# Sixteen groups of a LoRA feed-forward kernel on TensorE, written out without a loop

## The chip, the cores and the metric

The kernel runs on one core of a Trainium2 chip. What counts is the device time of one execution in microseconds (us). Within a core several engines work side by side, each with its own stream of instructions: TensorE (PE) multiplies matrices, VectorE (DVE) and ScalarE (ACT) do element-wise work, SyncE (SP) issues most of the transfers. They wait for one another by semaphores. TensorE shows twice in a profile: PE is a matmul, PEld the load of the weights that precedes it. The rows marked PEldq are TensorE's control instructions: branches, register loads, waits.

## What is computed

128 sequences of 32 tokens with 512 features pass through two residual layers. The second one takes nearly all of the time that the change touches; for each sequence it picks one of 16 adapters:

```python
def lora_add(base, inp, A, B):
    Ab = A[layer_idx][lora_indices]
    Bb = B[layer_idx][lora_indices]
    t = jnp.einsum('bri,bni->bnr', Ab, inp)
    return base + jnp.einsum('bor,bnr->bno', Bb, t) * SCALE
gate = lora_add(jnp.einsum('bnh,fh->bnf', x, W_gate), x, A_gate, B_gate)
up = lora_add(jnp.einsum('bnh,fh->bnf', x, W_up), x, A_up, B_up)
act = jax.nn.silu(gate) * up
down = lora_add(jnp.einsum('bnf,hf->bnh', act, W_down), act, A_down, B_down)
```

Here the hidden size is 512, the inner size 1376 and the rank of an adapter 16. A small mixture of rank-8 experts follows (`post` below), and its result is added to the residual.

## The kernel before

The first 257 us prepare: weights are joined, sequences sorted by adapter, and the first layer is applied. Then 16 **groups** of 8 sequences (256 tokens) follow, one after the other, and this is the part that the change rewrites, on TensorE alone.

A group has 11 **blocks** of 128 columns of the inner size (the last has 96). Each number is kept as a high and a low part, so that a product takes three matmuls (high by high, high by low, low by high). In block f, `gate_up` forms gate and up in one PSUM bank, 12 matmuls each, and adds the adapters' part by `b` and `t`; ScalarE takes the silu, VectorE multiplies, both split the result into `act_hi` and `act_lo`; two blocks later `down` multiplies it with 12 matmuls. `lora_a` forms `t` of the next group near the end of a group, and `transpose_x1` brings the next group's input into place. `post(g-1, f)` finishes the group before, in small steps among the blocks.

Where a group of sequences needs two adapters at most, a shorter form is possible: one matmul with `b_mix` and `t_mix` in place of three, two in place of three in `lora_a`, narrower columns in `down`. Whether it is, is known only at run time: `is_pair` holds a flag for each group. Here all 16 groups take the short form.

TensorE's program before has the groups in a loop: `groups` calls `body` once for group 0, runs a loop of seven turns with two groups in each (L331), and calls it once more for group 15. `body` loads the flag (L799), tests it (L800), and the whole group stands behind the test twice, first in the short form and then in the long one. At the end of the short form an unconditional jump leads over the long one, some 520 matmuls with their weight loads. `lora_a` has a test of its own (L694, L695), with 16 matmuls in the short form and 24 in the long one, which is jumped over likewise.

VectorE and ScalarE have loops over the groups as well, which the change leaves alone, and so are SP's transfers.

Of the kernel before, what the change touches and what calls it, by code (L numbers as in the profile page):

```python
# [32 lines left out]
P = 128  # L33
# [7 lines left out]
FB = (F + P - 1) // P  # L41
# [5 lines left out]
GB, GT = 8, 8 * SEQ  # L47
NG = NB // GB
FH = [6, FB - 6]
FHC = [sum(FW[:6]), sum(FW[6:])]  # L50
DR = SPT * R
W2T = DR + W2C + DR
CW = DR + E1 * R1 + 1
HALF = (DR + W2C) // 2
# [69 lines left out]
def adaln_ffn_program(nc, d, out):  # L124
    ctx = ExitStack()
    with ctx:
# [32 lines left out]
        is_pair = Z.place("is_pair", [1, NG], I32)  # L159
# [56 lines left out]
        wu_hi = Y.place("wu_hi", [P, KC, F], F32R)  # L216
        wu_lo = Y.place("wu_lo", [P, KC, F], F32R)
# [26 lines left out]
        act_hi = [Y.place(f"act_hi{k}", [P, GT], F32R) for k in range(3)]  # L244
        act_lo = [Y.place(f"act_lo{k}", [P, GT], F32R) for k in range(3)]
        t_f = Region(nc, Y.at, top).place("t_f", [P, 2, GT], F32)
        sg = [Y.place(f"sg{k}", [P, GT], F32) for k in range(2)]
        t_hi = Y.place("t_hi", [P, 2, GT], F32R)
        t_lo = Y.place("t_lo", [P, 2, GT], F32R)
        assert Y.at >= y2 + 4 * F * 4  # L250
        xo = [Y.place("xo0", [P, 2, D], F32), xo1]
        xt_hi = Y.place("xt_hi", [P, KC, GT], F32R)
        xt_lo = Y.place("xt_lo", [P, KC, GT], F32R)
        b_mix = [Y.place(f"b_mix{k}", [P, 2, P], F32R) for k in range(2)]
        b_hi = [T2.place(f"b_hi{k}", [P, 2, P], F32R) for k in range(2)]
# [72 lines left out]
        def groups(eng, body):  # L328

            body(0, 0, 0, True, False)  # L330
            with eng.Fori(0, (NG - 2) // 2) as it:  # L331
                body(2 * it + 1, 1, it, False, False)
                body(2 * it + 2, 0, it + 1, False, False)
            body(NG - 1, 1, NG // 2 - 1, False, True)
# [229 lines left out]
        def _(pe):  # L564
            def three(dst, lhs, rhs, start, stop):

                pe.matmul(dst, lhs[0], rhs[0], start=start, stop=False)  # L567
                pe.matmul(dst, lhs[0], rhs[1], start=False, stop=False)  # L568
                return pe.matmul(dst, lhs[1], rhs[0], start=False, stop=stop)  # L569
# [113 lines left out]
            def transpose_x1(g, par, turn):  # L683
                pe.wait_ge(x1_loaded[par], 16 * GB * (turn + 1))
                wait(pe, out_ready, 2 * (g - 1) if not isinstance(g, int) or g > 1 else 0)
                for u in range(2):
                    for c in range(KC):
                        last = pe.transpose(m_bank[u][:, c * P:(c + 1) * P], xo[par][:, u, c * P:(c + 1) * P], ident[:, :])  # L688
                    last.then_inc(x1_transposed, 1)

            pair_reg, next_pair_reg = pe.alloc_register("pe_pair"), pe.alloc_register("pe_next_pair")

            def lora_a(g):
                pe.reg_load(next_pair_reg, is_pair[0:1, bass.ds(g, 1)])  # L694
                with pe.If_ne(next_pair_reg, 0):  # L695
                    lora_a_of(g, True)
                with pe.Else():
                    lora_a_of(g, False)

            def lora_a_of(g, pair):  # L700
                pe.wait_ge(xt_hi_ready, 2 * (g + 1))
                pe.wait_ge(xt_lo_ready, 2 * (g + 1))
                pe.wait_ge(agu_mixed, g + 1)
                pe.wait_ge(agu_lo_ready, g + 1)
                for q in range(2):
                    dst = m_bank[0][:, q * GT:(q + 1) * GT]
                    for c in range(KC):
                        lhs = [x[:, c * 2 + q, :, :].rearrange("p b r -> p (b r)") for x in (agu_hi, agu_lo)]
                        if pair:
                            pe.matmul(dst, lhs[0], xt_hi[:, c, :], start=(c == 0), stop=False)  # L710
                            last = pe.matmul(dst, lhs[0], xt_lo[:, c, :], start=False, stop=(c == KC - 1))  # L711
                        else:
                            last = three(dst, lhs, (xt_hi[:, c, :], xt_lo[:, c, :]), c == 0, c == KC - 1)
                last.then_inc(lora_a_done, 1)

            def gate_up(g, f, first, pair):
                w, cols = FW[f], slice(f * P, f * P + FW[f])
                dst = gu_bank[f % 2]
                if first and f == 0:
                    pe.wait_ge(stage_hi, ST_W)  # L720
                    pe.wait_ge(stage_lo, ST_W)
                if f != 1:
                    wait(pe, mul_done, g * FB + (f - 1 if f else 0))
                for q, weights in enumerate(((wg_hi, wg_lo), (wu_hi, wu_lo))):
                    part = dst[0:w, q * GT:(q + 1) * GT]
                    for c in range(KC):
                        three(part, [x[:, c, cols] for x in weights], (xt_hi[:, c, :], xt_lo[:, c, :]), c == 0, False)
                    if q == 0:
                        pe.wait_ge(b_hi_ready, g * FB + f + 1)
                        pe.wait_ge(b_lo_ready, g * FB + f + 1)  # L730
                        if f == 0:
                            pe.wait_ge(t_hi_ready, g + 1)
                            pe.wait_ge(t_mix_ready, g + 1)
                            pe.wait_ge(t_lo_ready, g + 1)
                    if pair:
                        last = pe.matmul(part, b_mix[f % 2][:, q, 0:w], t_mix[:, q, :], start=False, stop=True)  # L736
                    else:
                        last = three(part, (b_hi[f % 2][:, q, 0:w], b_lo[f % 2][:, q, 0:w]), (t_hi[:, q, :], t_lo[:, q, :]),
                                     False, True)
                last.then_inc(gu_done, 1)  # L740

            def down(g, f, first, pair, tiles=(0, 1)):
                w = FW[f]
                if first:
                    pe.wait_ge(stage_hi, ST_W + f + 1)
                    pe.wait_ge(stage_lo, ST_W + f + 1)
                pe.wait_ge(ad_hi_ready, g * FB + f + 1)
                pe.wait_ge(ad_lo_ready, g * FB + f + 1)
                pe.wait_ge(act_hi_ready, g * FB + f + 1)
                pe.wait_ge(act_lo_ready, g * FB + f + 1)  # L750
                if f == 0:
                    wait(pe, acc_added, 4 * g)
                    wait(pe, lp_copied, 2 * g)
                for u in tiles:
                    a_hi, a_lo = (x[f % 3][0:w, u * P:(u + 1) * P] for x in (act_hi, act_lo))
                    for lhs, table in ((a_hi, w2_hi), (a_hi, w2_lo), (a_lo, w2_hi)):
                        for h in range(2):

                            a, b = 0, HALF
                            if pair and u == h:  # L760
                                a, b = (DR // 2, HALF) if u == 0 else (0, HALF - DR // 2)
                            c0 = u * DR + h * HALF
                            last = pe.matmul(bank[2 * u + h][:, a:b], lhs, table[0:w, f, c0 + a:c0 + b],  # L763
                                             start=(f == 0 and table is w2_hi and lhs is a_hi),
                                             stop=(f == FB - 1 and lhs is a_lo))
                if 1 in tiles:
                    last.then_inc(down_done, 1)

            def post(h, at):

# [21 lines left out]
                            .then_inc(mix_done, 1)  # L792

            pe.wait_ge(order_ready, 6)
            transpose_x1(0, 0, 0)
            lora_a(0)

            def body(g, par, turn, first, last):
                pe.reg_load(pair_reg, is_pair[0:1, bass.ds(g, 1)])  # L799
                with pe.If_ne(pair_reg, 0):  # L800
                    blocks(g, par, turn, first, last, True)
                with pe.Else():
                    blocks(g, par, turn, first, last, False)

            def blocks(g, par, turn, first, last, pair):
                for f in range(FB):
                    gate_up(g, f, first, pair)
                    if not first:
                        post(g - 1, f)
                    if f >= 2:  # L810
                        if f == FB - 1 and not last:
                            transpose_x1(g + 1, 1 - par, turn + par)
                        down(g, f - 2, first, pair)
                down(g, FB - 2, first, pair, [0])
                if not last:
                    lora_a(g + 1)
                down(g, FB - 2, first, pair, [1])
                down(g, FB - 1, first, pair)

            groups(pe, body)  # L820
            for at in range(6):
                post(NG - 1, at)

# [712 lines left out]
```

## Time and profile before

| what | value |
|---|---|
| runs shown | 1275.01, 1269.92, 1275.01 us (median 1275.01) |
| span of the profiled execution, first to last instruction | 1276.1 us |
| PE busy | 1158.5 us (91%), 8252 matmuls |
| DVE busy | 626.8 us (49%) |
| ACT busy | 495.0 us (39%) |
| mean granted TensorE clock | 0.951 |

The profiled execution's span is 1.1 us above the median of the runs, so the two may be taken for one another. TensorE is the busy engine. In the chain of work that ended last, 85% of the span is TensorE's work, and the next item, 6%, is called "issue": time in which an engine waited for nothing that the profile shows.

### The profile page before, as it was taken

What the parts mean: (1) busy time and instruction counts of PE and PEld (TensorE: products, weight loads), DVE (VectorE), ACT (ScalarE), POOL (GpSimd) and SP (SyncE); (2) the same over time, 40 slices, a digit from 0 to 9 for tenths busy, and PEclk for the clock granted to TensorE, in tenths of its full rate; (3) what the DMA queues carried; (4) which work ended last, traced back from release to release, by engine and by line L of the source; (5) the groups of instructions that cost most, each with busy time, mean ns of one, the idle gap of its engine ahead of it and who ended that gap; (6) DMA issues with size and microseconds to landing.
All of it is one profiled execution on the core that took longest, in us unless ns stands there. A gap on an engine that the chain in (4) does not pass through costs nothing.

```text
span 1276.1 us, 26322 instructions
## 1 busy us (share of the span) xinstructions
PE 1158.5 (91%) x8252; PEld 1098.6 (86%) x8253; DVE 626.8 (49%) x1678; ACT 495.0 (39%) x1381; POOL 29.0 (2%) x21
## 2 busy tenths in 40 slices
PE   5999789599999799979997999799979997999997
PEld 4787568499999799979997989799979997999996
DVE  5564544556555445545444545444544454445453
ACT  3233112345444344434343434343434343434442
POOL 1000610000000000000000000000000000000000
PEclk9999899889999999989998989999989999999998
DMA  7330686542231313231313131313131313131310
GB/s 253 128 129 29 193 252 194 165 113 80 60 94 42 90 29 92 53 87 33 96 46 87 33 94 42 87 30 97 45 86 30 90 47 88 31 95 46 90 29 18
DMA packets 100183, 109.17 MB, mean 86 GB/s; under 512 B 18320, under 2 KB 71312, under 8 KB 99130
## 3 DMA queue, kind: packets, MB, share of 16 engines
q1 hardware_dynamic: 91946, 88.60, 25.2%
q10 hardware_dynamic: 6928, 12.76, 2.7%
q0 software_dynamic: 1152, 5.64, 1.5%
q8 instruction: 109, 1.79, 0.6%
q14 instruction: 48, 0.39, 0.1%
HBM read 86.04 MB, written 20.88 MB: 84 GB/s over the span
## 4 chain that ended last, share of the span: by engine, by line
PE 85%; issue 6%; DMA 3%; SPq 3%; DVE 2%; ACT 0%; ACTq 0%
PE bank L763 22%; PE bank L567 18%; PE bank L569 17%; PE bank L568 17%; PE bank L736 3%; PE bank L791 2%; DMA xs<-in_x 2%; PE bank L710 1%; PE bank L711 1%; PE bank L688 1%; DMA wd<-in_w_down 1%; SPq L493 1%; SPq L378 1%; PE bank L780 1%; DVE xl L1065 1%
## 5 line engine op out<-in xcount | busy, mean ns | idle before, releaser
L567 PE MATMUL bank<-xt_hi,wg_hi 128*128 128x256 f32 (+1 forms) x704 | 209.1, 297 | 60.6 <-issue 60.6
L1414 DVE TENSOR_TENSOR sg<-sg,bank 128x256 f32<-128x256 f32 (+1 forms) x176 | 73.9, 420 | 358.7 <-ACT sg L1022 358.6
L1022 ACT ACTIVATE sg<-bank 128x256 f32<-128x256 f32 (+1 forms) x176 | 67.5, 383 | 455.0 <-PE bank L736 454.9
L569 PE MATMUL bank<-xt_hi,wg_lo 128*128 128x256 f32 (+1 forms) x704 | 204.8, 291 | 0.0
L568 PE MATMUL bank<-xt_lo,wg_hi 128*128 128x256 f32 (+1 forms) x704 | 204.6, 291 | 0.0
L567 PE MATMUL bank<-xt_hi,wu_hi 128*128 128x256 f32 (+1 forms) x704 | 201.6, 286 | 0.0
L569 PE MATMUL bank<-xt_hi,wu_lo 128*128 128x256 f32 (+1 forms) x704 | 201.0, 286 | 0.0
L568 PE MATMUL bank<-xt_lo,wu_hi 128*128 128x256 f32 (+1 forms) x704 | 200.9, 285 | 0.0
L567 PEld LDWEIGHTS bank<-xt_hi,wg_hi 128*128 128x128 f32 (+1 forms) x704 | 138.0, 196 | 64.7 <-issue 64.0
L763 PE MATMUL bank<-w_hi,act_hi 128*128 128x274 f32 (+1 forms) x704 | 161.0, 310 | 0.0
L763 PE MATMUL bank<-w_lo,act_hi 128*128 128x274 f32 (+1 forms) x704 | 152.1, 297 | 0.0
L763 PE MATMUL bank<-w_hi,act_lo 128*128 128x274 f32 (+1 forms) x704 | 151.5, 297 | 0.0
L569 PEld LDWEIGHTS bank<-xt_hi,wg_lo 128*128 128x128 f32 (+1 forms) x704 | 138.3, 196 | 0.0
L568 PEld LDWEIGHTS bank<-xt_lo,wg_hi 128*128 128x128 f32 (+1 forms) x704 | 137.8, 196 | 0.0
L567 PEld LDWEIGHTS bank<-xt_hi,wu_hi 128*128 128x128 f32 (+1 forms) x704 | 135.8, 193 | 0.0
L568 PEld LDWEIGHTS bank<-xt_lo,wu_hi 128*128 128x128 f32 (+1 forms) x704 | 135.1, 192 | 0.0
L569 PEld LDWEIGHTS bank<-xt_hi,wu_lo 128*128 128x128 f32 (+1 forms) x704 | 134.8, 191 | 0.0
L763 PEld LDWEIGHTS bank<-w_hi,act_hi 128*128 128x128 f32 (+1 forms) x704 | 113.7, 190 | 7.2 <-issue 7.2
L763 PEld LDWEIGHTS bank<-w_lo,act_hi 128*128 128x128 f32 (+1 forms) x704 | 114.5, 190 | 0.0
L763 PEld LDWEIGHTS bank<-w_hi,act_lo 128*128 128x128 f32 (+1 forms) x704 | 114.3, 190 | 0.0
L736 PE MATMUL bank<-t_mix,b_mix 128*128 128x256 f32 (+1 forms) x352 | 101.0, 287 | 2.6 <-DVE b_lo L1065 2.1
L1065 DVE TENSOR_TENSOR act_lo<-sg,act_hi 128x256 fp32r<-128x256 f32 (+1 forms) x176 | 74.8, 425 | 38.5 <-ACT act_hi L828 38.5
(209 smaller groups left out, 1883.4 us busy)
## 6 DMA issues: line engine op xcount, KB each, us to landing
bst<-in_b_gu SPq DMA_DIRECT2D x128, 96.0 KB, 3.0
ad<-in_a_down SPq DMA_DIRECT2D x128, 88.0 KB, 2.2
bst<-in_b_gu SPq DMA_DIRECT2D x128, 76.0 KB, 2.7
xs<-in_x SPq DMA_DIRECT2D x136, 64.0 KB, 2.3
x_sorted<-x1o ACTq DMA_DIRECT2D x34, 256.0 KB, 2.5
agu<-in_a_gu SPq DMA_DIRECT2D x128, 64.0 KB, 1.9
xo<-x_sorted SPq DMA_DIRECT2D x128, 64.0 KB, 1.8
out<-xo SPq DMA_DIRECT2D x124, 64.0 KB, 1.6
```

The lines of the kernel that those rows point to most:

```text
L378: sp.dma_start(bst[h][j * R:(j + 1) * R, :, :], d["b_gu"][loras[j]][:, :, c0:c0 + FHC[h]])\
L493: sp.dma_start(xs[k][:, j, :, :], d["x"][b]).then_inc(xs_loaded[k], 16)
L567: pe.matmul(dst, lhs[0], rhs[0], start=start, stop=False)
L568: pe.matmul(dst, lhs[0], rhs[1], start=False, stop=False)
L569: return pe.matmul(dst, lhs[1], rhs[0], start=False, stop=stop)
L688: last = pe.transpose(m_bank[u][:, c * P:(c + 1) * P], xo[par][:, u, c * P:(c + 1) * P], ident[:, :])
L736: last = pe.matmul(part, b_mix[f % 2][:, q, 0:w], t_mix[:, q, :], start=False, stop=True)
L763: last = pe.matmul(bank[2 * u + h][:, a:b], lhs, table[0:w, f, c0 + a:c0 + b], start=(f == 0 and table is w2_hi and lhs is a_hi), stop=(f ...
L791: pe.matmul(m_bank[u][:, :], comb_t[:, u * P:(u + 1) * P], b2[:, u, LP:W2C], start=True, stop=True)\
L1022: act.activation(sg[f % 2][0:FW[f], :], gu_bank[f % 2][0:FW[f], 0:GT], ACT.Silu).then_inc(silu_done, 1)
L1065: return dve.tensor_tensor(dst, src, hi.bitcast(F32), ALU.subtract)
L1414: dve.tensor_tensor(s, s, gu_bank[f % 2][0:FW[f], GT:2 * GT], ALU.mult).then_inc(mul_done, 1)
```

## The change

TensorE's loop goes; a Python loop writes its 16 groups out one behind the other, so that no instruction jumps back. All 16 flags are loaded into 16 registers once, ahead of group 0. A helper `by_kind` puts the test around what differs: the adapters' part of each `gate_up`, the matmuls of each `down`, and those of each `lora_a`. That is 11 + 12 + 1 tests in a group (one `down` is made in two halves), 384 in all, each with a jump over the other form when the short one was taken. The waits for semaphores now stand ahead of the test instead of at the first matmul. In `gate_up` the adapters' part of both gate and up comes after all 24 plain matmuls; the count of matmuls that run stays the same.

```diff
-            pair_reg, next_pair_reg = pe.alloc_register("pe_pair"), pe.alloc_register("pe_next_pair")
+            pair_regs = [pe.alloc_register(f"pe_pair{g}") for g in range(NG)]
+
+            def by_kind(g, do):
+
+                with pe.If_ne(pair_regs[g], 0):
+                    do(True)
+                with pe.Else():
+                    do(False)
 
             def lora_a(g):
-                pe.reg_load(next_pair_reg, is_pair[0:1, bass.ds(g, 1)])
-                with pe.If_ne(next_pair_reg, 0):
-                    lora_a_of(g, True)
-                with pe.Else():
-                    lora_a_of(g, False)
-
-            def lora_a_of(g, pair):
                 pe.wait_ge(xt_hi_ready, 2 * (g + 1))
...
+                by_kind(g, lora_a_of)
...
-                        three(part, [x[:, c, cols] for x in weights], (xt_hi[:, c, :], xt_lo[:, c, :]), c == 0, False)
-                    if q == 0:
-                        pe.wait_ge(b_hi_ready, g * FB + f + 1)
-                        pe.wait_ge(b_lo_ready, g * FB + f + 1)
...
+                pe.wait_ge(b_hi_ready, g * FB + f + 1)
+                pe.wait_ge(b_lo_ready, g * FB + f + 1)
+                if f == 0:
+                    pe.wait_ge(t_hi_ready, g + 1)
+                    pe.wait_ge(t_mix_ready, g + 1)
+                    pe.wait_ge(t_lo_ready, g + 1)
+
+                def lora_b(pair):
+                    k = f % 2
+                    terms = ((b_mix[k], t_mix),) if pair else ((b_hi[k], t_hi), (b_hi[k], t_lo), (b_lo[k], t_hi))
+                    for q in range(2):
+                        for n, (b, t) in enumerate(terms):
+                            last = pe.matmul(parts[q], b[:, q, 0:w], t[:, q, :], start=False,
+                                             stop=(q == 1 and n == len(terms) - 1), skip_group_check=True)
+                    last.then_inc(gu_done, 1)
+
+                by_kind(g, lora_b)
...
+                by_kind(g, tables)
...
             pe.wait_ge(order_ready, 6)
+            pe.reg_load(pair_regs, is_pair[0:1, :])
...
-            def body(g, par, turn, first, last):
-                pe.reg_load(pair_reg, is_pair[0:1, bass.ds(g, 1)])
-                with pe.If_ne(pair_reg, 0):
-                    blocks(g, par, turn, first, last, True)
-                with pe.Else():
-                    blocks(g, par, turn, first, last, False)
...
-            groups(pe, body)
+            for g in range(NG):
+                first, last = g == 0, g == NG - 1
```

The order of TensorE's instructions shows it at two places. The first is the end of a group. Before, in the loop, the short form ends with the jump of L800, and the long form of the whole group stands behind it (its first rows are the last two here):

```order
L763 MATMUL bank<-w_hi,act_lo_135 128x306
L763 MATMUL bank<-w_hi,act_lo_135 128x274
L800 UNCONDITIONAL_BRANCH
L320 REGISTER_ALU
L567 MATMUL bank<-xt_hi,wg_hi 128x256 [waits mul_done]
```

Where that jump lands, the next group of the loop begins with its flag and its test:

```order
L802 UNCONDITIONAL_BRANCH
L799 ISA
L799 TENSOR_LOAD is_pair
L800 COMPARE_AND_BRANCH
L320 REGISTER_ALU
L567 MATMUL bank<-xt_hi,wg_hi 128x256 [waits mul_done]
```

After, the last `down` of a group ends with a jump over its own 12 matmuls of the long form, and the next group's first matmul stands right behind them:

```order
L775 MATMUL bank<-w_hi,act_lo_135 128x274
L695 UNCONDITIONAL_BRANCH
L775 MATMUL bank<-w_hi,act_hi_132 128x306 x2
L775 MATMUL bank<-w_lo,act_hi_132 128x306 x2
L775 MATMUL bank<-w_hi,act_lo_135 128x306 x2
L775 MATMUL bank<-w_hi,act_hi_132 128x306 x2
L775 MATMUL bank<-w_lo,act_hi_132 128x306 x2
L775 MATMUL bank<-w_hi,act_lo_135 128x306 x2
L697 UNCONDITIONAL_BRANCH
L732 MATMUL bank<-xt_hi,wg_hi 128x256 [waits mul_done]
```

So the jump over a whole group, the flag and the group's test are gone there, and 12 skipped matmuls are left.

The second place is the adapters' part in a block. Before, in the short form, it is one matmul between gate and up (and another behind up), and the wait for `b` is at that matmul:

```order
L569 MATMUL bank<-xt_hi,wg_lo 128x256
L729 REGISTER_ALU
L736 MATMUL bank<-t_mix,b_mix_145 128x256 [waits b_lo_ready,b_hi_ready]
L567 MATMUL bank<-xt_hi,wu_hi 128x256
```

After, both come behind up, and the wait is at the test:

```order
L732 MATMUL bank<-xt_hi,wu_lo 128x256
L695 COMPARE_AND_BRANCH [waits t_mix_ready,t_hi_ready,t_lo_ready,b_lo_ready,b_hi_ready]
L746 MATMUL bank<-t_mix,b_mix_145 128x256 x2
L695 UNCONDITIONAL_BRANCH
L746 MATMUL bank<-t_hi,b_hi_147 128x256
L746 MATMUL bank<-t_lo,b_hi_147 128x256
L746 MATMUL bank<-t_hi,b_lo_149 128x256
L746 MATMUL bank<-t_hi,b_hi_147 128x256
L746 MATMUL bank<-t_lo,b_hi_147 128x256
L746 MATMUL bank<-t_hi,b_lo_149 128x256
L697 UNCONDITIONAL_BRANCH
```

The wait (in block 0 for `t` too) has moved behind 12 more matmuls, and from a matmul to a branch; six matmuls of the long form are jumped over.

## Rows read from the trace of the kernel before

**Rows 1.** Page, chain of work that ended last: share of the span by engine.

```profile
PE 85%; issue 6%; DMA 3%; SPq 3%; DVE 2%; ACT 0%; ACTq 0%
```

**Rows 2.** Waits: engine, line waited for, us in total, times, longest.

```profile
PE bank L567 <- issue: 60.6, 15, 7.3
```

**Rows 3.** Timeline of PE, start us, us, instruction: ends of groups 2 and 3.

```profile
433.70 0.43 PE L763 MATMUL bank<-w_hi,act_lo 128*128 128x274 f32 x2
433.97 0.28 PE L710 MATMUL bank<-xt_hi,agu_hi 128*128 128x256 f32 x1
...
435.74 0.28 PE L711 MATMUL bank<-xt_lo,agu_hi 128*128 128x256 f32 x1
435.86 0.44 PE L763 MATMUL bank<-w_hi,act_hi 128*128 128x306 f32 x2
...
438.04 0.43 PE L763 MATMUL bank<-w_hi,act_lo 96*128 96x306 f32 x2
445.12 0.58 PE L567 MATMUL bank<-xt_hi,wg_hi 128*128 128x256 f32 x1 [6.66 <-issue]
...
504.90 0.43 PE L763 MATMUL bank<-w_hi,act_lo 96*128 96x306 f32 x2
506.89 0.38 PE L567 MATMUL bank<-xt_hi,wg_hi 128*128 128x256 f32 x1 [1.56 <-issue]
```

**Rows 4.** Control instructions by line: count, ns min/median/max, first and last start.

```profile
L800 PEldq COMPARE_BRANCH  x32: 69/1704/4962, 254.7 to 1258.9; - x32
L331 PEldq COMPARE_BRANCH  x7: 80/4899/5282, 439.4 to 1204.5; - x7
L800 PEldq COMPARE_BRANCH  x1: 3368/3368/3368, 502.8 to 502.8; - x1
L695 PEldq COMPARE_BRANCH  x32: 63/127/328, 248.6 to 1198.2; - x32
L695 PEldq COMPARE_BRANCH  x1: 197/197/197, 500.6 to 500.6; - x1
L704 PEldq EVENT_SEMAPHORE  x1: 1002/1002/1002, 432.3 to 432.3; - x1
L750 PEldq EVENT_SEMAPHORE  x192: 51/51/676, 269.5 to 1258.4; - x192
```

**Rows 5.** Groups 1, 3, 4; all 15: us, PE, PEld, DVE, ACT, POOL busy, PE clock, DMA.

```profile
319.70:377.30 57.60, 57.52 (x454) 56.15 (x454) 29.12 (x86) 25.37 (x76) 0.00 (x0) 1.00 0.29 75
...
445.10:505.40 60.30, 60.21 (x454) 58.84 (x454) 27.59 (x81) 25.41 (x76) 0.00 (x0) 0.95 0.23 59
506.80:564.50 57.70, 57.53 (x454) 56.16 (x454) 29.27 (x86) 25.44 (x76) 0.00 (x0) 1.00 0.25 67
...
sum 884.70, PE 883.04 PEld 862.55 DVE 418.13 ACT 376.46 POOL 0.00; mean PE 58.87 PEld 57.50 DVE 27.88 ACT 25.10 POOL 0.00
```

**Rows 6.** Timeline of DVE around the end of group 3.

```profile
505.01 0.69 DVE L1065 TENSOR_TENSOR t_lo<-t_f,t_hi 128x512 fp32r<-128x512 f32 x1
...
505.94 0.35 DVE L1444 SCALAR_TENSOR_TENSOR comb<-mask_down,bank 128x64 f32<-128x64 f32 x2
```

**Rows 7.** The tile ad around the same end: its issues, time to landing.

```profile
L402 SPq DMA_DIRECT2D ad<-in_a_down x8: 328/333/1303, 501.2 to 506.2; - x8
...
DMA to landing us min/median/max: 1.9/2.2/3.8
```

**Rows 8.** Timeline of PE in group 0: the two waits for adapters' parts.

```profile
260.73 0.36 PE L736 MATMUL bank<-t_mix,b_mix 128*128 128x256 f32 x1 [0.47 <-DVE t_lo L1065]
...
269.24 0.36 PE L736 MATMUL bank<-t_mix,b_mix 128*128 128x256 f32 x1 [2.11 <-DVE b_lo L1065]
```

**Rows 9.** Chain behind the last group, between comb and the transposes.

```profile
1261.93 0.80 issue
```

**Rows 10.** 510 to 550 us: packets of TensorE's program (q8), and busy times.

```profile
q8 instruction: 3, 0.05, 0.5%
...
510.00:550.00 40.00, 40.00 (x316) 38.86 (x316) 19.98 (x64) 18.55 (x59) 0.00 (x0) 1.00 0.23 61
```

More of the change, by code:

```diff
@@ L704, in lora_a_of @@
                 pe.wait_ge(agu_lo_ready, g + 1)
+                by_kind(g, lora_a_of)
+            def lora_a_of(pair):
                 for q in range(2):
@@ L714, in lora_a_of, with gate_up @@
                 last.then_inc(lora_a_done, 1)
-            def gate_up(g, f, first, pair):
+            def gate_up(g, f, first):
                 w, cols = FW[f], slice(f * P, f * P + FW[f])
@@ L723, in gate_up @@
                     wait(pe, mul_done, g * FB + (f - 1 if f else 0))
-                for q, weights in enumerate(((wg_hi, wg_lo), (wu_hi, wu_lo))):
-                    part = dst[0:w, q * GT:(q + 1) * GT]
+                parts = [dst[0:w, q * GT:(q + 1) * GT] for q in range(2)]
+                for part, weights in zip(parts, ((wg_hi, wg_lo), (wu_hi, wu_lo))):
                     for c in range(KC):
-                        three(part, [x[:, c, cols] for x in weights], (xt_hi[:, c, :], xt_lo[:, c, :]), c == 0, False)
-                    if q == 0:
-                        pe.wait_ge(b_hi_ready, g * FB + f + 1)
-                        pe.wait_ge(b_lo_ready, g * FB + f + 1)
[L731 to L739, printed above, removed]
@@ L740, in gate_up @@
-                last.then_inc(gu_done, 1)
-            def down(g, f, first, pair, tiles=(0, 1)):
+                        for n, (k, m) in enumerate(((0, 0), (0, 1), (1, 0))):
+                            pe.matmul(part, weights[k][:, c, cols], (xt_hi, xt_lo)[m][:, c, :],
+                                      start=(c == 0 and n == 0 and part is parts[0]), stop=False, skip_group_check=True)
+                pe.wait_ge(b_hi_ready, g * FB + f + 1)
+                pe.wait_ge(b_lo_ready, g * FB + f + 1)
@@ L743, in down @@
+                by_kind(g, lora_b)
+            def down(g, f, first, tiles=(0, 1)):
                 w = FW[f]
@@ L753, in down, with tables @@
                     wait(pe, lp_copied, 2 * g)
[L754 to L767, printed above, removed]
+                def tables(pair):
+                    for u in tiles:
+                        a_hi, a_lo = (x[f % 3][0:w, u * P:(u + 1) * P] for x in (act_hi, act_lo))
+                        for lhs, table in ((a_hi, w2_hi), (a_hi, w2_lo), (a_lo, w2_hi)):
+                            for h in range(2):
+                                a, b = 0, HALF
+                                if pair and u == h:
+                                    a, b = (DR // 2, HALF) if u == 0 else (0, HALF - DR // 2)
+                                c0 = u * DR + h * HALF
+                                last = pe.matmul(bank[2 * u + h][:, a:b], lhs, table[0:w, f, c0 + a:c0 + b],
+                                                 start=(f == 0 and table is w2_hi and lhs is a_hi),
+                                                 stop=(f == FB - 1 and lhs is a_lo))
+                    if 1 in tiles:
+                        last.then_inc(down_done, 1)
+                by_kind(g, tables)
             def post(h, at):
@@ L794, in _ @@
             pe.wait_ge(order_ready, 6)
+            pe.reg_load(pair_regs, is_pair[0:1, :])
             transpose_x1(0, 0, 0)
             lora_a(0)
-            def body(g, par, turn, first, last):
-                pe.reg_load(pair_reg, is_pair[0:1, bass.ds(g, 1)])
-                with pe.If_ne(pair_reg, 0):
-                    blocks(g, par, turn, first, last, True)
-                with pe.Else():
-                    blocks(g, par, turn, first, last, False)
-            def blocks(g, par, turn, first, last, pair):
+            for g in range(NG):
+                first, last = g == 0, g == NG - 1
                 for f in range(FB):
-                    gate_up(g, f, first, pair)
+                    gate_up(g, f, first)
                     if not first:
@@ L811, in blocks @@
                         if f == FB - 1 and not last:
-                            transpose_x1(g + 1, 1 - par, turn + par)
-                        down(g, f - 2, first, pair)
-                down(g, FB - 2, first, pair, [0])
+                            transpose_x1(g + 1, (g + 1) % 2, (g + 1) // 2)
+                        down(g, f - 2, first)
+                down(g, FB - 2, first, [0])
                 if not last:
                     lora_a(g + 1)
-                down(g, FB - 2, first, pair, [1])
-                down(g, FB - 1, first, pair)
-            groups(pe, body)
+                down(g, FB - 2, first, [1])
+                down(g, FB - 1, first)
             for at in range(6):
```

## The prediction

> **What bounds the kernel now.** The chain of work comes first: TensorE has 85% of the span, and the next item, 6%, is "issue" [rows 1]. The list of waits then says where that is: TensorE stood idle 15 times, 60.6 us in all, before one matmul, the first plain one of a group, and no other engine was the cause [rows 2]. With 16 groups there are 15 passages from one to the next, so every passage has such a hole. The timeline shows a long and a short one [rows 3]: after group 2 nothing runs for 6.66 us, after group 3 for 1.56 us. The long ones lie where the loop turns back, the short ones within a turn.
>
> The control rows say what fills them [rows 4]. The jump over the long form of the group (L800) takes 3.37 us behind group 3: it starts at 502.8, and TensorE's matmuls end at 504.90 + 0.43 = 505.33 [rows 3]. So the control stream is 2.5 us ahead of the matmuls, which is why only part of the jump shows; loading the flag and testing it come behind it, and 1.56 us are lost. The turn of the loop (L331) is a second jump of 4.9 us, and nothing is left to hide it. A jump over a little is another thing: the tests and jumps of `lora_a` (L695, 16 of each) take 0.06 to 0.33 us.
>
> The holes cost twice. A group that runs at full clock takes 57.52 us (group 1, granted clock 1.00; group 4 alike), while group 3, with the same 454 matmuls, took 60.21 at 0.95 [rows 5]. Within a group TensorE is busy throughout, so it alone sets the pace there: VectorE has 29 of 58 us, ScalarE 25.
>
> **The change, part by part.**
>
> *The passages.* The jump over a group, the flag and the turn of the loop all go: 60.6 us [rows 2]. A hole also costs a little at its start: a pair of `down` matmuls is followed after 0.27 us (433.70 to 433.97) though its row lasts 0.43 [rows 3], so the next matmul would start 0.16 before the end from which the hole is counted. That is 15 x 0.16 = 2.4 us.
>
> *The clock.* The 15 groups behind group 0 kept TensorE busy for 883.0 us [rows 5]. At full clock 14 of them would take 14 x 57.52 = 805.3, and the last, which has 24 matmuls fewer (430), some 54.8 (24 x 0.11 less): 860.1 in all, so 22.9 us went to low clock. I take 23: the low stretches follow the holes, and from 510 to 550 us, where there is none, the clock is 1.00 [rows 10]. Not all of it is certain, since group 4 kept its clock across a hole of 1.56 us; none of it (0) is the other bound.
>
> *The 384 tests.* One costs a test of about 0.07 us and a jump of 0.20 to 0.33, by the rows of L695 [rows 4]. In the control stream that is 24 x 0.27 to 0.40 = 6 to 10 us of a group of 57, and the stream has the time, as it runs 2.5 us ahead and then stands until TensorE has made room. So the question is only whether TensorE feels a test. The one place that shows it is `lora_a`: its flag, its test and its jump are passed in every group, and TensorE's matmuls keep their step through it, 0.27 us on the way in (433.70 to 433.97) and 0.12 on the way out (435.74 to 435.86) [rows 3]. I take 0, and bound it from above by the test alone, 384 x 0.07 = 27 us.
>
> *The waits at the tests.* A branch that waits holds the whole control stream, where a waiting matmul lets it go on filling. So each must be met before the lead is used up. Part of the waits of `down` hold the stream already before, as wait instructions of their own, and these take their least time, 0.05 us, with one of 0.68 among 192 (L750) [rows 4]. The exception is `lora_a` (L704), which holds the stream 1.0 us for the next group's input, from 432.3 to 433.35. There the lead falls to 0.6 us (the first matmul is at 433.97) and no hole comes of it; in the changed kernel a test of 0.07 us comes behind that wait instead of ahead of it. Cost 0.
>
> *The next late thing at a passage.* Without the hole the next group starts at 505.2 instead of 506.9, so what VectorE and SP do there must keep up. `t_lo` is ready at 505.70 [rows 6]; TensorE wants it after 24 matmuls of 0.12 us, at 508.0, and the stream 2.5 us earlier, at 505.5: it would wait 0.2 us with most of its lead left. (With the wait between gate and up, as before, only 12 matmuls would cover it.) `comb` is ready at 506.3 and wanted behind block 0, at 508.3. The adapters' `ad` are issued from 501.2 to 506.2 and land 2.2 us later [rows 7], at 508.7, when ScalarE has its first use of them at about 508.6; what TensorE needs of that comes two blocks later. All fit, so I cost the passage at 0. Were that cover gone, TensorE would wait for the latest of them; `t_lo` and `comb` have about 2 us to spare.
>
> *Group 0.* TensorE waited there 2.1 us for `b_lo` and 0.5 for `t_lo` [rows 8]. Both waits move behind 12 more matmuls, 1.4 us: at most 0.5 + 1.4 = 1.9 saved, 0 if something else is late; I take 1.4.
>
> *The end.* Behind group 15 the jump over the long form delayed the last transposes: TensorE went on 0.80 us after `comb` was ready [rows 9]. I take 0.6. The 16 flags are loaded ahead of group 0, while TensorE waits for its first input; cost 0.
>
> The sum: 60.6 + 2.4 + 23 + 1.4 + 0.6 = 88.0 us. From the span of 1276.1 that leaves 1188.1. The span lies 1.1 us above the median of the runs shown (1275.0), so the time should be **1187 us**. The scatter of the runs (1270 to 1275) and the bounds of group 0 and the passages give 1180 to 1195 for this case, and 1214 with the upper bound of the tests.
>
> **A rule of the Trainium skill beside these rows.** The jumps of L800 and L331 take 3.4 and 4.9 us, those of L695 0.2 to 0.33, and what differs is how far they lead [rows 4]. The Trainium skill, page "Runtime: NRT & Kernel Launch", section "Instruction fetch mechanics", says that a taken branch whose target lies outside the fetched window stalls until the target has been brought in; the rows agree. The Trainium skill, page "Advanced Engine Details and Errata", section "Control Flow Timing", gives about 51 ns for a jump and 108 for a compare-and-branch: by it 384 tests that nothing hides would cost, as an estimate, 384 x 0.159 = 61 us, and the time would be 1248; the rows have 0.20 to 0.33 and 0.07 instead.
>
> **The rivals.**
>
> *Short jumps that miss.* A short jump may lead into the next piece of the program, not yet there, and then stall like the long ones. From 510 to 550 us TensorE ran 316 matmuls on 3 packets of its program [rows 10], some 105 to a packet. The changed kernel jumps over 222 in a group (11 x 6 + 11 x 12 + 24), so about 2 jumps of a group lead into another packet, 32 in all. At 3.4 to 5.0 us less the lead of 2.5 [rows 4], that is 32 x 0.9 to 2.5 = 29 to 80 us: 1216 to 1267. Against it: of 16 jumps at L695 none took over 0.33 us. By the Trainium skill, page "Runtime: NRT & Kernel Launch", section "Instruction fetch mechanics", the window is two pages, which speaks against it too.
>
> *The clock keeps falling.* If the low stretches come from the work itself and not from the holes, the 23 us stay: 1210. For it: most groups had one. Against it: groups 1 and 4 at 1.00 [rows 5].
>
> *A wait takes the hole's place.* If `t`, `comb` or `ad` come later than I read, a passage keeps, say, the 1.5 us of a short hole: 15 x 1.5 = 22, and with half of the clock's 23, 1209 to 1221. Against it: the margins above.
>
> *Slower: every test empties TensorE.* If a test lets go only when the queued matmuls are done, each costs its test, its jump and at least a matmul's step of 0.12 for a new start, 0.39 to 0.52: 384 of them 150 to 200 us, so 1337 to 1387. It decides from 88.0 / 384 = 0.23 us a test. For it: the change puts two jumps around two matmuls in every block, and branches now carry the waits. Against it: `lora_a`, which shows no hole [rows 3].
>
> **How the numbers follow.** The forecast has 0.78, the clock 0.08, a wait at the passages 0.06, missing jumps 0.04, slower 0.04. The likeliest, 1187, is the prediction. The range starts at its own lower end and takes in the clock's case, the tests' upper bound and the lower part of the waits': 1180 to 1214. A difference within 0.5% (6 us) is about what a measurement of this kernel can't tell from no change. All cases but the last are faster by more than that: 0.95; within it 0.01; slower 0.04.
>
> **What would show it.** Right: no idle time "issue" before the first matmul of a group; the rows of the tests 0.06 to 0.35 us each; groups 57.4 us from start to start; a clock of 1.00 from about 320 us to the last group; TensorE's share near 97%. Wrong: idle time before the matmuls behind a test (the adapters' parts, `down`); tests of several us; the wait of `lora_a` growing, with a hole behind it; low clock without holes.

## The result and the profile after

| | before | after |
|---|---|---|
| median | 1274.38 us (1269.92 to 1275.01) | 1188.17 us (1187.45 to 1192.65) |
| span of the profiled execution | 1276.1 us | 1186.9 us |
| PE busy | 1158.5 us (91%) | 1135.3 us (96%) |
| mean granted TensorE clock | 0.951 | 0.98 |

The ratio is 0.9347, with a 95% interval of 0.9319 to 0.9375: 6.5% faster. The forecast was 1187, with TensorE's share near 97%.

The page of the changed kernel has this chain of work that ended last, by engine (against [rows 1]):

```profile
PE 88%; SPq 4%; DVE 3%; DMA 2%; issue 2%; ACT 1%; DVEq 0%; ACTq 0%
```

"issue" has fallen from 6% to 2%. TensorE's waits (against [rows 2]) hold no idle time before the first matmul of a group any more. Of the groups two longer waits are left, the first in group 1, for the tile `b2` (buffer numbers are left out in the rows), and the second in group 0. Two of 0.2 us for `act_hi`, both in group 0, stand further down the list.

```profile
PE bank L794 <- DMA b<-b_dram: 2.5, 1, 2.5
PE bank L746 <- DVE b_lo L1074: 2.0, 1, 2.0
```

The timeline of PE at the ends of groups 0, 1 and 2 (against [rows 3]): the first matmul of the next group (L732) follows the last pair of `down` (L775) after 0.27 us, the step within a `down`.

```profile
310.31 0.43 PE L775 MATMUL bank<-w_hi,act_lo 96*128 96x306 f32 x2
310.58 0.28 PE L732 MATMUL bank<-xt_hi,wg_hi 128*128 128x256 f32 x1
...
371.78 0.43 PE L775 MATMUL bank<-w_hi,act_lo 96*128 96x306 f32 x2
372.05 0.28 PE L732 MATMUL bank<-xt_hi,wg_hi 128*128 128x256 f32 x1
...
429.21 0.43 PE L775 MATMUL bank<-w_hi,act_lo 96*128 96x306 f32 x2
429.48 0.28 PE L732 MATMUL bank<-xt_hi,wg_hi 128*128 128x256 f32 x1
```

From start to start group 1 takes 61.5 us and group 2 57.43, and so do all behind it. The control instructions by line (against [rows 4]): 384 tests and 384 jumps, none over 0.33 us, and the wait of `lora_a`.

```profile
L695 PEldq COMPARE_BRANCH  x768: 71/123/334, 246.6 to 1170.9; - x192
L704 PEldq EVENT_SEMAPHORE  x16: 51/1398/1457, 246.5 to 1112.3; - x16
```

Busy times in the stretches of group 0, group 1, and groups 3 to 14 (against [rows 5]): in the last, 689 us, TensorE is never idle and its clock is 1.00 throughout.

```profile
250.30:310.50 60.20, 57.78 (x443) 56.97 (x443) 35.28 (x87) 31.25 (x88) 0.00 (x0) 0.95 0.35 95
310.60:372.00 61.40, 58.91 (x456) 57.72 (x455) 30.92 (x92) 26.45 (x81) 0.00 (x0) 0.97 0.29 75
...
429.50:1118.60 689.10, 689.10 (x5450) 675.42 (x5449) 367.23 (x1081) 317.53 (x961) 0.00 (x0) 1.00 0.27 71
```

### The profile page after: what moved, and what is told of

It reads as the page before. It is cut to its first block, busy times and chain, and to the rows that moved or that the text cites. A ratio compares the mean times of both kernels' runs of the same rounds, so it can differ in the third digit from the quotient of the medians.

```text
span 1186.9 us, 26727 instructions
## 1 busy us (share of the span) xinstructions
PE 1135.3 (96%) x8252; PEld 1078.7 (91%) x8253; DVE 626.1 (53%) x1678; ACT 494.7 (42%) x1381; POOL 28.9 (2%) x21
## 4 chain that ended last, share of the span: by engine, by line
PE 88%; SPq 4%; DVE 3%; DMA 2%; issue 2%; ACT 1%; DVEq 0%; ACTq 0%
PE bank L732 41%; PE bank L775 23%; PE bank L567 4%; PE bank L568 4%; PE bank L569 4%; PE bank L746 3%; PE bank L805 2%; DMA xs<-in_x 1%; PE bank L714 1%; PE bank L713 1%; PE bank L688 1%; SPq L378 1%; DMA wd<-in_w_down 1%; DVE xl L1074 1%; PE bank L794 1%
## 5 line engine op out<-in xcount | busy, mean ns | idle before, releaser
L732 PE MATMUL bank<-xt_hi,wg_hi 128*128 128x256 f32 (+1 forms) x704 | 201.2, 286 | 0.0
L732 PE MATMUL bank<-xt_lo,wu_hi 128*128 128x256 f32 (+1 forms) x704 | 199.2, 283 | 0.0
L732 PE MATMUL bank<-xt_lo,wg_hi 128*128 128x256 f32 (+1 forms) x704 | 199.0, 283 | 0.0
L732 PE MATMUL bank<-xt_hi,wg_lo 128*128 128x256 f32 (+1 forms) x704 | 198.3, 282 | 0.0
L732 PE MATMUL bank<-xt_hi,wu_hi 128*128 128x256 f32 (+1 forms) x704 | 198.1, 281 | 0.0
L732 PE MATMUL bank<-xt_hi,wu_lo 128*128 128x256 f32 (+1 forms) x704 | 197.8, 281 | 0.0
L775 PE MATMUL bank<-w_hi,act_hi 128*128 128x274 f32 (+1 forms) x704 | 161.5, 311 | 0.4 <-ACT act_hi L837 0.4
L775 PE MATMUL bank<-w_lo,act_hi 128*128 128x274 f32 (+1 forms) x704 | 152.7, 298 | 0.0
L775 PE MATMUL bank<-w_hi,act_lo 128*128 128x274 f32 (+1 forms) x704 | 152.1, 298 | 0.0
L732 PEld LDWEIGHTS bank<-xt_hi,wg_hi 128*128 128x128 f32 (+1 forms) x704 | 132.3, 188 | 0.7
L732 PEld LDWEIGHTS bank<-xt_hi,wg_lo 128*128 128x128 f32 (+1 forms) x704 | 132.2, 188 | 0.0
L732 PEld LDWEIGHTS bank<-xt_hi,wu_lo 128*128 128x128 f32 (+1 forms) x704 | 131.8, 187 | 0.0
L732 PEld LDWEIGHTS bank<-xt_lo,wg_hi 128*128 128x128 f32 (+1 forms) x704 | 131.5, 187 | 0.0
L732 PEld LDWEIGHTS bank<-xt_hi,wu_hi 128*128 128x128 f32 (+1 forms) x704 | 131.1, 186 | 0.0
L732 PEld LDWEIGHTS bank<-xt_lo,wu_hi 128*128 128x128 f32 (+1 forms) x704 | 130.9, 186 | 0.0
L775 PEld LDWEIGHTS bank<-w_hi,act_hi 128*128 128x128 f32 (+1 forms) x704 | 113.5, 190 | 8.0 <-issue 8.0
L775 PEld LDWEIGHTS bank<-w_lo,act_hi 128*128 128x128 f32 (+1 forms) x704 | 114.9, 190 | 0.0
L775 PEld LDWEIGHTS bank<-w_hi,act_lo 128*128 128x128 f32 (+1 forms) x704 | 114.8, 190 | 0.0
L837 ACT ACTIVATE act_hi<-sg 128x256 fp32r<-128x256 f32 (+1 forms) x176 | 73.5, 418 | 45.3 <-DVE sg L1423 45.3
```

Source lines behind the costliest of these rows:

```text
L732: pe.matmul(part, weights[k][:, c, cols], (xt_hi, xt_lo)[m][:, c, :], start=(c == 0 and n == 0 and part is parts[0]), stop=False, skip_gro ...
L837: return act.activation(dst, src, ACT.Copy)
```

## Experiments

The theory: what cost time is a jump to code that TensorE has not fetched yet, whether a loop or a test makes it; a jump over a little costs nothing that TensorE feels; and in the groups the clock falls only behind an idle TensorE. The rivals: the loop as such; the new place of the adapters' part; the tests. Where several kernels ran together, their ratios are to the same runs of the kernel before.

**Only the loop written out** (e1). The kernel before, with one edit:

```diff
-            groups(pe, body)
+            for g in range(NG):
+                body(g, g % 2, g // 2, g == 0, g == NG - 1)
```

> The kernel before with its loop written out and nothing else: the test still stands around the whole group, so each of the 15 passages keeps one jump over some 520 matmuls, and only the turn of the loop is gone. My theory (a jump costs by where it leads, whether a loop or a test makes it): the 15 holes become like the nine short ones of before, 1.5 to 3.2 us, mean 2.2, 33 us in all in place of 60.6; most of them still cost a group its clock (some 18 of the 23 us). That gives 1276 - 28 - 5 = 1243 us, 1233 to 1255. Rival (the loop itself is the cost, and writing it out is the whole gain): holes gone, 1187 to 1195.

Measured: 1230.0 us, ratio 0.9659 (0.9615 to 0.9703). Its waits of PE and its group tests:

```profile
PE bank L567 <- issue: 27.3, 16, 2.3
```

```profile
L800 PEldq COMPARE_BRANCH  x32: 69/1690/4379, 250.7 to 1208.5; - x32
```

All 15 passages keep a hole of 1.3 to 2.4 us, and one group has a second, 1.3 us, a few us behind its jump. The rival falls: without any loop, about half of the gain over the kernel before is had, 46 us, and 42 are missing. The time fell 3 us below my range and 13 below the 1243 of its sum, by two things. The holes came to 27.3 us where I took 33 from the short ones of before. And the granted clock fell behind 7 of the 15 passages only: without the holes, groups 1 to 15 are 11.9 us shorter than in the profile of before, where I had given them 5. So a hole of 1.3 to 2.4 us does not always cost a group its clock.

**The loop kept, the tests small** (e2). The changed kernel with `body` under `groups` again:

```diff
+            def body(g, par, turn, first, last):
+                pe.reg_load(pair_reg, is_pair[0:1, bass.ds(g, 1)])
...
-            for g in range(NG):
-                first, last = g == 0, g == NG - 1
+            groups(pe, body)
```

> The changed kernel with TensorE's loop put back (seven turns of two groups, flag loaded once a group), the small tests kept. My theory: no hole within a turn; at the six turns the jump back costs 4.9 us less the lead of 2.5, with the flag some 2.9 us, 17 in all, and the clock of the groups behind them 1.5 to 2.7 us each, 9 to 16. So 1188 + 26 to 33 = 1214 to 1221 us. Rival (the small tests are the whole gain, the turn is hidden): 1187 to 1192. Rival (the loop is the whole cost): above 1240.

Measured: 1216.0 us, ratio 0.9535 (0.9511 to 0.9559), within my range. Its waits of PE, the turn of its loop, and a group in front of a turn, one behind it and the next:

```profile
PE bank L733 <- issue: 14.2, 6, 2.5
```

```profile
L331 PEldq COMPARE_BRANCH  x7: 75/3981/4076, 428.3 to 1142.8; - x7
```

```profile
372.70:430.50 57.80, 57.80 (x456) 56.28 (x454) 30.81 (x91) 26.68 (x81) 0.00 (x0) 1.00 0.29 74
432.90:492.10 59.20, 59.16 (x454) 57.93 (x455) 28.14 (x83) 25.20 (x76) 0.00 (x0) 0.97 0.24 63
492.10:549.90 57.80, 57.80 (x456) 56.27 (x454) 30.77 (x91) 26.65 (x81) 0.00 (x0) 1.00 0.28 75
```

Six turns, six holes of 2.2 to 2.5 us, none elsewhere at a passage. Five of the six groups behind a turn lose clock, as the one shown with 0.97 does; group 5, behind the shortest hole (2.16 us), stays at 1.00. From group 2 on no other group loses any: the clock falls where the holes are, though not behind each. So both halves of the change are needed: small tests alone leave 28 us, the loop written out alone leaves 42.

**No tests** (e3). `by_kind` only calls `do(True)`:

```diff
-                with pe.If_ne(pair_regs[g], 0):
-                    do(True)
-                with pe.Else():
-                    do(False)
+                do(True)
```

> The changed kernel without any test: every group takes the short form (leaves out the choice of form; with these inputs all 16 groups take it anyway). My theory: the 384 tests and jumps, some 100 us of the control stream, are hidden behind the matmuls, so the time stays: 1186 to 1190 us, groups 57.4 us from start to start. Rival (TensorE feels the tests): up to 27 us less, with a group some 1.7 us shorter.

Measured: 1186.5 us, ratio 0.9292 (0.9268 to 0.9315). The interval touches that of the changed kernel (0.9319 to 0.9375) no more, but they were not run together, and a group says what the tests cost. Group 3 of this kernel; from group 2 on its groups are 57.43 us from start to start, as in the changed one:

```profile
428.90:486.30 57.40, 57.40 (x456) 56.26 (x455) 30.59 (x91) 26.44 (x81) 0.00 (x0) 1.00 0.27 71
```

TensorE feels none of the 384 tests. What this profile has less lies in groups 0 and 1: group 1's hole is 0.7 us in place of 2.5, and the clock falls in neither group, so that they take 58.3 and 58.2 us in place of 60.3 and 61.5. Its start-up was 4.7 us longer, which takes most of that back.

**The adapters' part between gate and up, as before** (e4).

```diff
+                for q, weights in enumerate(((wg_hi, wg_lo), (wu_hi, wu_lo))):
...
+                    if q == 0:
+                        pe.wait_ge(b_hi_ready, g * FB + f + 1)
...
+                    by_kind(g, lora_b)
```

> The changed kernel with gate_up's order as before: the adapters' part of gate between gate and up, with the waits for b and t there, so 35 tests in a group in place of 24. My theory: the new place of the adapters' part is not needed for the gain; t_lo, ready at a passage about 0.5 us behind the last matmul, still comes 0.9 us ahead of its use. 1186 to 1192 us, no hole at the passages. Rival (without the move t_lo takes the hole's place): 0.5 to 1 us at each of 15 passages and some clock, 1195 to 1210.

Measured: 1190.5 us, ratio 0.9321 (0.9294 to 0.9347). The starts of groups 2 and 3 on PE:

```profile
434.68 0.28 PE L731 MATMUL bank<-xt_hi,wg_hi 128*128 128x256 f32 x1
...
491.94 0.28 PE L731 MATMUL bank<-xt_hi,wg_hi 128*128 128x256 f32 x1
```

No hole at a passage from group 2 on: 12 matmuls do cover `t_lo`, and the rival falls. A group takes 57.26 us here, 0.17 less than with the adapters' part behind up; the difference is spread over many matmuls by a few ns each, and I don't know its cause.

**More tests** (e5). n tests ahead of each of the 24, each with a jump over one dead matmul:

```diff
+            EXTRA = [0, 0, 1, 2, 3, 4, 5, 6, 7, 8, 10, 12, 14, 16, 20, 0]
...
+                for _ in range(EXTRA[g]):
+                    with pe.If_ne(pair_regs[g], 0):
+                        pass
+                    with pe.Else():
+                        pe.matmul(gu_bank[0][:, 0:GT], wg_hi[:, 0, 0:P], xt_hi[:, 0, :], start=False, stop=False,
+                                  skip_group_check=True)
```

> The changed kernel with n more tests (each with its jump over one matmul that never runs) ahead of each of a group's 24 tests; n grows from group to group: groups 1 to 15 have 0, 1, 2, 3, 4, 5, 6, 7, 8, 10, 12, 14, 16, 20, 0. My theory (the control stream runs up to 2.5 us ahead and only its total matters until the lead is used up): a test with its jump takes 0.25 us; the tests ahead of the adapters' part and of the down behind it use up one lead together, so up to n = 4 or 5 a group stays at 57.4 us from start to start; then it rises, by at most 24 x 0.25 = 6 us for each further n, and the whole comes to 1400 to 1480 us. Rival (each test empties TensorE's queue): a group grows from n = 1 on, by 6 us or more for each n.

Measured: 2019.8 us (one run). The groups with n = 1, 2, 3, 4 and that with 20:

```profile
376.30:434.10 57.80, 57.66 (x456) 56.30 (x455) 30.59 (x91) 26.43 (x81) 0.00 (x0) 1.00 0.28 72
434.20:493.40 59.20, 58.59 (x455) 56.57 (x455) 30.75 (x91) 26.60 (x81) 0.00 (x0) 1.00 0.26 66
493.50:559.40 65.90, 60.12 (x455) 56.77 (x455) 31.11 (x92) 26.48 (x81) 0.00 (x0) 1.00 0.26 68
559.50:632.80 73.30, 60.40 (x456) 56.70 (x455) 30.68 (x90) 26.44 (x80) 0.00 (x0) 1.00 0.23 59
...
1723.10:1949.20 226.10, 96.24 (x455) 87.99 (x455) 30.92 (x90) 26.52 (x80) 0.00 (x0) 0.65 0.06 16
```

Both forecasts miss. A group is nearly flat at n = 1 (+0.4 us from start to start) and bends between 2 (+1.9) and 3 (+8.6), earlier than I had it, then gains 7 us and more for each n. The rise from n = 16 (197.9 us) to 20 is 28.3 us for 72 more tests, since the one `lora_a` of a group belongs to the next: 0.39 us for a test with its jump, where I had put 0.25 (in the control rows one starts 0.36 us behind the other). As an estimate, two places in a row with 1 + 3 tests each need 8 x 0.39 = 3.1 us, over the lead of 2.5; with 1 + 1, 1.6, they do not. With 1 + 2 it is 2.3 us, which should still fit and yet cost 1.9 us, so the estimate gives the bend only roughly. The control stream's own wait in `lora_a` shows its room going: 1.07 us at n = 1, 0.69 at 2, and 0.05, the least that such rows show, at 3.

```profile
L711 PEldq EVENT_SEMAPHORE  x3: 51/687/1066, 427.7 to 552.2; - x3
```

So one test more in a place empties nothing, but the room is small: three more in each place cost 8.6 us a group.

**Dead code of growing length** (e6). At the start of groups 2 to 15 a jump over N matmuls that never run:

```diff
+            DEAD = [0, 0, 16, 32, 64, 96, 128, 192, 256, 320, 384, 448, 520, 640, 800, 1024]
...
+                    with pe.If_ne(pair_regs[g], 0):
+                        pass
+                    with pe.Else():
+                        for _ in range(DEAD[g]):
```

> The changed kernel with one jump over dead matmuls at the start of a group; groups 2 to 15 have 16, 32, 64, 96, 128, 192, 256, 320, 384, 448, 520, 640, 800 and 1024 of them. My theory (what counts is whether the target is already fetched): up to a certain distance, between 24 and 520 matmuls, a jump takes 0.2 to 0.33 us and leaves no hole; beyond it the jump takes 3.3 to 5.0 us however far it leads, and the hole is that less the lead of 2.5, 0.8 to 2.5 us. Rival (the skipped program is read through): the jump's time grows with the distance, 3.4 us at 520, so 0.8 at 128, 1.7 at 256 and 6.7 at 1024.

Measured: 1221.8 us (one run). The control instructions at N = 32, 96, 128, 192, 640 and 1024; the longer of a pair is the jump (in the fourth row it stands alone):

```profile
L818 PEldq COMPARE_BRANCH  x2: 72/240/407, 426.4 to 426.6; - x2
...
L818 PEldq COMPARE_BRANCH  x2: 72/230/389, 541.3 to 541.4; - x2
...
L818 PEldq COMPARE_BRANCH  x2: 72/1132/2192, 598.7 to 598.9; - x2
...
L818 PEldq COMPARE_BRANCH  x1: 3851/3851/3851, 656.6 to 656.6; - x1
...
L818 PEldq COMPARE_BRANCH  x2: 72/1943/3814, 1025.1 to 1025.2; - x2
...
L818 PEldq COMPARE_BRANCH  x2: 72/1970/3867, 1147.1 to 1147.2; - x2
```

A step, not a slope: 0.2 to 0.4 us up to 96 matmuls, 2.2 at 128, then 3.4 to 4.9, and 3.9 at 1024. The jump of 2.2 us leaves next to no hole (0.05 us), as it is no longer than the lead, 2.2 us at that place; those from 192 on leave 1.2 to 2.9 us. The skipped program is not read through; the target is fetched or not. The trace shows the fetch: TensorE's program comes in packets of 16 KB on queue q8, and within the jump at N = 192 (656.64 to 660.49) one starts at 657.53 and ends at 659.01.

```profile
q8 instruction: 1, 0.02, 2.4%
```

So it is in all 53 jumps of over 3 us in the profiles of before, e1, e2 and this run: a packet starts during each, and the jump ends 1.3 to 2.2 us behind a packet's end. At N = 128 the packet had started 0.75 us ahead of the jump. In none of the 16 jumps of `lora_a` before did one start, and in one of the 384 after. The Trainium skill, page "Runtime: NRT & Kernel Launch", section "Instruction fetch mechanics", says that a taken branch to a target outside the fetched window has to wait for the target's page, and the runs agree. This is the cost that the change removed, put back by itself: 34 us for ten jumps over 128 matmuls and more, with the clock behind them. One jump (N = 448) had a second hole behind it, in the middle of plain matmuls:

```profile
907.84 0.58 PE L732 MATMUL bank<-xt_hi,wg_lo 128*128 128x256 f32 x1 [3.24 <-issue]
```

It ends 1.35 us behind the next packet's end (906.49), and the second hole of e1 1.41 us behind one (614.18): here too TensorE goes on as it does after a jump, once a packet is in.

**The hole in group 1** (e7, with the changed kernel beside it as e8). The tile `b2` of group 0 is loaded by SP behind eight loads of `ad`. Half of it now goes ahead of them, since its place is free one block earlier:

```diff
+            def load_b2_first(u):
+                n = ST_N - 1 + (u == 0)
+                sp.wait_ge(stage_lo, n)
...
+            load_b2_first(1)
             loras = of_group(1, lora_regs, lora_slot, NC2)
             load_ad(1, loras)
+            load_b2_first(0)
```

> The changed kernel with SP's order changed in one place: half of the loads of b2 for group 0 (one of bm and four of b2) are issued ahead of the eight loads of ad for group 1, as soon as their place is free. My theory: the one hole that is left at a passage, 2.5 us in group 1 before the matmuls that read b2, closes, since the last of the b2 loads is issued some 2.5 us earlier, and with it goes the low clock behind it (1.5 us): group 1 takes 57.4 to 58.5 us from start to start in place of 61.5, and the time is 3 to 4 us below that of the changed kernel. Rival (the loads of ad come late instead): group 1 as long as before or longer.

> The changed kernel again, beside the one with b2 earlier on the same chip: 1185 to 1192 us, group 1 some 61.5 us, groups 2 to 14 57.43 us from start to start.

Measured: 1186.7 us (ratio 0.9308, 0.9290 to 0.9326) against 1192.1 (0.9351, 0.9331 to 0.9372) on the same chip. Group 1 with b2 earlier:

```profile
318.40:375.80 57.40, 57.40 (x457) 56.26 (x455) 30.85 (x92) 26.48 (x81) 0.00 (x0) 1.00 0.30 77
```

The hole and the low clock behind it are gone: 57.43 us from start to start against 59.6 in e8's profile and 61.5 in the first one. That is 2 to 4 us; the medians differ by 5.4, and where the rest lies is not shown: in the two profiles the start-up goes the other way, 257.9 us with b2 earlier and 253.8 without.

**Both together** (e9), that is e4's order and e7's loads, with e7 again (e10).

> The changed kernel with b2 loaded earlier and with the adapters' part of gate back between gate and up, so the two differences that gave something by themselves: group 1 without its hole (2.5 us and 1.5 us of clock) and groups of 57.27 in place of 57.43 us (14 x 0.16 = 2.2 us). If they add up, the groups from 2 on take 57.27, group 1 57.3 to 58.5, and the time is 5 to 6 us below the changed kernel and about 2 us below the one with b2 earlier alone: 1182 to 1187 us. Rival (the wait for t_lo, 12 matmuls earlier, or group 0's waits take it back): group 0 or 1 longer by 2 us or more, and the time no lower than that of the one with b2 earlier.

> The kernel with b2 earlier again, beside the one with both differences on the same chip: 1185 to 1190 us, groups 1 to 14 57.43 us.

Measured: 1187.2 us (ratio 0.9324, 0.9300 to 0.9349) against 1187.0 (0.9315, 0.9291 to 0.9339). From group 1 on, e9's groups (its busy times for group 1 and for 2 to 14):

```profile
312.50:369.70 57.20, 57.20 (x455) 56.06 (x455) 30.84 (x92) 26.47 (x81) 0.00 (x0) 1.00 0.29 75
369.70:1114.00 744.30, 744.30 (x5903) 729.51 (x5902) 398.12 (x1170) 344.07 (x1041) 0.00 (x0) 1.00 0.28 72
```

In the trace the two differences add up (57.27 us for each group, no hole), and group 0 is no longer than in e10's profile (59.5 us against 60.4). In the time they don't show: 1187.2 is just outside my range and no lower than e10, and 2 us is less than what the start-up scatters.

## Why the prediction came out, point by point

**The bound and the passages** held as argued: the holes were jumps to code far away, e1, e2 and e6 show each kind by itself, a packet of the program comes in during each of these jumps (e6), and all 60.6 us went. **The clock** came back wholly behind group 1, 1.00 from 324 us to the end of the groups; e1 and e2 show low clock, from group 2 on, only in groups behind a hole. **The tests** cost nothing (e3), as the place of `lora_a` had suggested. My price for one, 0.27 to 0.40 us, held (0.36 to 0.39 in e5), but I did not say how near the limit it is. **The wait of `lora_a`** grew from 1.0 to 1.4 us, as its test now comes behind it, and no hole came of it.

Two steps missed. **"Group 0 ... I take 1.4"**: group 0 took 60.3 us, against 60.1 before (from 257.57 to the last matmul's step, 317.62). The wait for `b_lo` was 2.0 us again, only two blocks later. A later wait does not shorten it, as the cause lies further back. VectorE itself stood idle ahead of the chain that ends in `b_lo`, for ScalarE's `w_hi`, and ScalarE for `w_stage`, a piece of the staged weights. SP issued that piece at 267.33, behind eight loads of `agu`, though its place had been free since 259.3:

```profile
270.70 0.73 DVE L1074 TENSOR_TENSOR w_lo<-w_stage,w_hi 128x548 fp32r<-128x548 f32 x1 [6.31 <-ACT w_hi L837]
```

```profile
270.00 0.66 ACT L837 ACTIVATE w_hi<-w_stage 128x548 fp32r<-128x548 f32 x1 [6.07 <-DMA w_stage<-w_dram]
```

```profile
261.64 5.60 SPq L368 DMA_DIRECT2D agu<-in_a_gu  x8
267.33 4.49 SPq L521 DMA_DIRECT2D w_stage<-w_dram  x3
```

So SP's order of loads sets the pace there; no run moved these loads.

**"The next late thing at a passage ... cost the passage at 0"**: I read one passage in the middle and went through `t_lo`, `comb` and `ad`, not `b2`. (For `ad` I took the median landing of [rows 7]; the last of the eight took the longest, 3.8 us, and landed at 510.0 instead of 508.7. No passage felt it.) At the passage from group 0, `b2` comes last on SP. Before, the passage's hole of 1.97 us covered it; without the hole TensorE waited 2.5 us for it, and the clock fell: 4.0 us in all. That was the rival "a wait takes the hole's place", at one passage of 15; e7 closed it.

The sum of the gains was therefore too large. From the first matmul of group 0 to the end of group 15 the two profiles differ by 1003.9 - 923.2 = 80.6 us, where the parts without the end made 87.4: 4.0 are group 1, 1.6 group 0, and about 1 is the step of the groups, 57.43 in place of 57.52 - 0.16. The time came out near 1187 all the same, since the start-up, which the change leaves alone, was 7.3 us shorter in the profile after:

```profile
257.57 0.41 PE L567 MATMUL bank<-xt_hi,wg_hi 128*128 128x256 f32 x1
```

```profile
250.28 0.41 PE L732 MATMUL bank<-xt_hi,wg_hi 128*128 128x256 f32 x1
```

(the first matmul of group 0, before and after). In the ten profiles of the experiments it lies at 251.3 to 257.9 us, whatever the change (253.8 for the changed kernel again, e8), so this is scatter; the agreement to 1 us is partly luck. The end gave 1.2 us where I had 0.6.

## What to carry to other kernels

Idle time that the profile calls "issue", at the same place in every turn, is to be looked for in the engine's control rows: there a jump shows its own time. A run-time choice is cheap where it is put around the few instructions that differ, so that the jump stays within what is fetched and behind the engine's queued work; around a whole body it costs microseconds at each passage, and the clock behind it. When a hole closes, go through all that it covered, and at the first passage too, where loads come in another order than in the steady state.

## What was unexpected of the hardware

The lead of TensorE's control stream over its matmuls was the same 2.6 us (2.57 or 2.58) at each of the 15 jumps at a group's end, in the kernel before and in e1. A test in each place costs nothing (e3); one extra test in each place cost 0.4 us a group, two 1.9 and three 8.6 (e5). The time of a jump has a step between 96 and 192 matmuls with their weight loads, and is 3.4 to 4.9 us from there to 1024 (e6), in which a packet of the program comes in. And such a jump may be followed by a second hole in straight code some microseconds later, 3.2 us in e6 and 1.3 in e1, which ends 1.4 us behind the next packet's end; why most jumps have none was not tried.
